# Attention's softmax divisor: the reciprocal moves from VectorE to GpSimd

## The chip, the cores and the metric

The kernel runs on one core of one Trainium2 chip. The metric is the device time of one execution in microseconds (us). The engines carry the profile's names: PE is TensorE (PEld its weight loads), DVE is VectorE, ACT is ScalarE, POOL is GpSimd, SP is SyncE.

## The reference, cut to what matters

The program is a small network of four blocks over 4 images of 256 tokens with 192 features: a selective scan, attention with a dense and a mixture-of-experts layer behind it, a second attention, and a layer that routes each token to one of 16 experts. The change lies in the two attentions. Each has 12 heads of width 16, and both end in the same arithmetic:

```python
attn = jax.nn.softmax(scores, axis=-1)
ctx = jnp.einsum('bhqk,bkhd->bqhd', attn, v).reshape(B, N, E)
x = x + ctx @ out_w.T + out_b
```

A softmax divides the exponentials by their sum. The kernel multiplies the unnormalised exponentials with the values first, and divides the 256 x 16 contexts of a head afterwards.

## The kernel before

All engines run programs written out by hand, which meet at semaphores. Nothing schedules them: what stands first in an engine's program runs first, and an instruction that waits holds all behind it on its engine.

An attention works through 12 groups `c` (4 images, each with 3 groups of 4 heads; `HT` is 3, `GROUPS` is 12). The first attention (stage 0) has the groups 0 to 11, the second (stage 1) the groups 12 to 23. In a group the 4 heads lie on 128 partitions, 32 apiece, and the 256 query tokens on the free dimension. The steps of one group, with their lines:

- PE makes queries and keys (`pair`, L1231), which ACT copies to SBUF (L627). PE makes scores (L1245), DVE takes the negated maximum over keys (L856), PE turns it (`fold`, L1253), and DVE adds it to the queries (L862).
- PE makes the turned scores (L1268), ACT takes the exponentials (L645), and PE multiplies them with the values (L1279). The values carry a column of ones, so row 16 of each head's 32 is the sum of the exponentials: the divisor.
- ACT copies the contexts from PSUM to `ctxu` (`context`, L638). DVE spreads each head's divisor over its 32 partitions (`divisor`: a stream shuffle into `den`, L868) and inverts it in place (L870). POOL multiplies `ctxu` with `den` into `ctxn` (`divide`, L457).
- After each third group PE projects one image (`project`, L1289) and DVE adds it to the residual (L875). In stage 1 DVE also begins the next norm there (L701 to L706), POOL raises the variances to the power of minus one half (`ln_rstd`, L414, 2 elements a partition, against a constant tile), and DVE applies it (L711).

`ctxu` and `den` have two buffers. `context(c)` on ACT and `divisor(c)` on DVE wait until `divide(c-2)` is done (semaphore `s_ctx`), and PE's turned scores of group c wait for `context(c-1)` (`s_ctxu`). In DVE's program `divisor(c-1)` stands ahead of the maximum of group c+2.

Of the kernel before, what the change touches and what calls it, by code (L numbers as in the profile page):

```python
# [11 lines left out]
F32 = mybir.dt.float32  # L12
# [3 lines left out]
ALU = mybir.AluOpType  # L16
# [3 lines left out]
P = 128  # L20
NB, IMG = 4, 16
SEQ = IMG * IMG
# [3 lines left out]
HC = C // 2  # L26
# [28 lines left out]
def program(nc, d, out):  # L55

    es = ExitStack()
    with es:
        def sb(name, shape, dt=F32, stack=es):
            return stack.enter_context(nc.sbuf_tensor(name, shape, dt))  # L60
# [56 lines left out]
        s_den, s_rden = sem("s_den"), sem("s_rden")  # L117
# [73 lines left out]
        qkT = sb("qkT", [P, QK, 2, SEQ], F32, sbk)  # L191
        nmx = sb("nmx", [P, 2, 2, P], F32, sbk)
        den = sb("den", [P, 2, SEQ], F32, sbk)
        ctxu = sb("ctxu", [P, 2, SEQ], F32, sbk)
        ctxn = sb("ctxn", [P, 2, HT, SEQ], F32, sbk)
        over = ExitStack()
# [200 lines left out]
        @block.gpsimd  # L397
        def _(pool):
            count = 0


            for ap, value in ((neghalf[:], -0.5), (xT[HC:HC + 1, 0, :], 1.0), (ones_row[:], 1.0), (dA[:, :, :, 0:1], 0.0), (xpad[:], 0.0)):
                if count:
                    pool.wait_ge(s_const, count)
                count += 1
                pool.memset(ap, value).then_inc(s_const, 1)

            def ln_rstd(n, q):

                pool.wait_ge(s_ln_var, norm_turn(n, q) + 1)  # L410
                if n == 0:
                    pool.wait_ge(s_const, 1)
                two = slice(2 * q, 2 * q + 2)
                pool.tensor_tensor(rstd[:, two], vare[:, two], neghalf[:, two], ALU.pow).then_inc(s_ln_rstd, 1)  # L414

            def ln_rstds(n, qs=range(NQT)):
                for q in qs:
                    ln_rstd(n, q)

            def times_c(k, g):  # L420
                i = NG * k + g
                if g == 0:
                    pool.wait_ge(s_crep, k + 1)
                pool.wait_ge(s_scan, 2 * (i + 1))
                up_to(pool, s_y, 2 * (i - NH + 1))

                pool.tensor_tensor(in_scan_order(hC[:, i % NH], k), as_scanned(hst[:, i % NH], k), as_scanned(Crep[:, k % 2], k),  # L427
                                   ALU.mult).then_inc(s_hc, 1)

            ln_rstds(0)  # L430
            pool.wait_ge(s_u, 1)
            pool.tensor_copy(uT[:].rearrange("p (b w h) -> p b w h", w=IMG, h=IMG),
                             u[:].rearrange("p (b h w) -> p b w h", h=IMG, w=IMG)).then_inc(s_uT, 1)
            for k in range(KD):
                for g in range(NG):
                    times_c(k, g)
                    if k + 1 < KD and g in (3, 4, 5, 6, 7):
                        {3: product, 4: d_rest, 5: rest, 6: d_low, 7: low}[g](pool, k + 1)
            ln_rstds(1)
            for qs in halves:  # L440
                ln_rstds(2, qs)
                ln_rstds(3, qs)

            pool.wait_ge(s_x1, 4)
            for ap, value in ((nmx[:], 0.0), (vaug[:], 0.0), (vaug[:, :, :, HD:HD + 1], 1.0), (lg8[:], NEG_PAD), (ones_e[:], 1.0), (mask[:, NT, :], 0.0),
                              (owners[:], 0.0), (xsT[HC:HC + 1, :, 0, :], 1.0), (hsT[HC:HC + 1, :, 0, :], 1.0)):
                pool.wait_ge(s_const, count)
                count += 1
                pool.memset(ap, value).then_inc(s_const, 1)
            pool.wait_ge(s_const, count)  # L450

            def divide(c):

                it = c // HT
                pool.wait_ge(s_rden, c + 1)
                up_to(pool, s_ao, it - 1)
                pool.tensor_tensor(ctxn[:, it % 2, c % HT, :], ctxu[:, c % 2, :], den[:, c % 2, :], ALU.mult).then_inc(s_ctx, 1)  # L457

            for c in range(GROUPS):
                divide(c)  # L460
            ln_rstds(4)
            ln_rstds(5)
            for c in range(GROUPS, 2 * GROUPS):
                if c % HT == 1 and c - HT > GROUPS:
                    ln_rstd(6, c // HT - 1 - NB)
                divide(c)
            ln_rstd(6, NB - 1)

            pool.wait_ge(s_slot, 1)
            pool.wait_ge(s_row, 1)  # L470
            pool.wait_ge(s_blank, 16)
            for t in range(NT):
                pool.indirect_dma_start(out=sorted_rows, out_offset=bass.IndirectOffsetOnAxis(ap=slot[:, t:t + 1], axis=0),
                                        in_=trows[:, t, :], in_offset=None).then_inc(s_sorted, 16)

            def bring_out(j, b):

                pool.wait_ge(s_ysc, j + 1)
                pool.indirect_dma_start(out=out, out_offset=bass.IndirectOffsetOnAxis(ap=xr[:, b, C:C + 1].bitcast(U32), axis=0),
                                        in_=ys[:, b, :], in_offset=None).then_inc(s_out[b], 16)  # L480

            for j in range(XT):
                bring_out(j, j % XB)
            for b in range(XB):
                pool.wait_ge(s_out[b], 16 * len(range(b, XT, XB)))
# [211 lines left out]
        def _(dve):  # L697
# [145 lines left out]
            def attention(st, src, dst, normed=None):  # L843

                if st == 0:
                    dve.wait_ge(s_const, 8)

                def values(q):
                    dve.wait_ge(s_v, 4 * st + q + 1)
                    dve.tensor_copy(vaug[:, 2 * q:2 * q + 2, :, 0:HD],  # L850
                                    ps[:, 7 if q == 0 else 4, 0:2 * C].rearrange("p (a h e) -> p a h e", a=2, h=HEADS)).then_inc(s_vaug_v, 1)

                def maximum(c):
                    dve.wait_ge(s_s, c + 1)
                    up_to(dve, s_fold, c - 1)
                    dve.tensor_reduce(nmx[:, c % 2].rearrange("p q (h e) -> p h q e", e=32)[:, :, :, HD],  # L856
                                      ps[:, 0:4, :].rearrange("p h (q k) -> p h q k", q=2), AX.X, ALU.max, negate=True).then_inc(s_mx, 1)

                def less_maximum(c):

                    dve.wait_ge(s_fold, c + 1)
                    dve.tensor_tensor(qkT[:, c % QK, 0, :], qkT[:, c % QK, 0, :], ps[:, 0, 0:SEQ], ALU.add).then_inc(s_q2, 1)  # L862

                def divisor(c):

                    dve.wait_ge(s_ctxu, c + 1)
                    up_to(dve, s_ctx, c - 1)
                    dve.stream_shuffle(den[:, c % 2, :], ctxu[:, c % 2, :], [HD] * 32).then_inc(s_den, 1)  # L868
                    dve.wait_ge(s_den, c + 1)
                    dve.reciprocal(den[:, c % 2, :], den[:, c % 2, :]).then_inc(s_rden, 1)  # L870

                def add_image(it):
                    dve.wait_ge(s_ao, it + 1)
                    b = it - st * NB
                    dve.tensor_tensor(dst[:, 2 * b:2 * b + 2, :], src[:, 2 * b:2 * b + 2, :],  # L875
                                      ps[:, projected_in(it), 0:2 * C].rearrange("p (a c) -> p a c", a=2), ALU.add).then_inc(s_attn, 1)
                    if normed is not None:
                        dve.wait_ge(s_attn, it + 1)
                        norm_stats(6, b, tiles(dst), 1e-5)

                first, end = st * GROUPS, (st + 1) * GROUPS
                values(0)
                values(1)
                for c in range(first, first + 2):
                    maximum(c)
                    less_maximum(c)
                for c in range(first, end):
                    if c > first:
                        divisor(c - 1)
                    if c + 2 < end:  # L890
                        maximum(c + 2)
                        less_maximum(c + 2)
                    if c % HT == 1 and c - HT > first:
                        add_image(c // HT - 1)
                    if normed is not None and c % HT == 2 and c - HT > first + 1:
                        norm_out(6, c // HT - 1 - st * NB, tiles(dst), tiles(normed))
                divisor(end - 1)
                add_image(end // HT - 1)
                if normed is not None:
                    norm_out(6, NB - 1, tiles(dst), tiles(normed))  # L900
# [694 lines left out]
```

## Time and profile before

| | |
|---|---|
| time, median of 3 runs | 746.8 us (746.36 to 748.08) |
| profiled execution, its own time | 751.56 us |
| its span | 749.8 us |
| busy: PE, DVE, ACT, POOL | 625.2, 440.0, 243.5, 221.7 us |
| stage 0, first divisor to last division | 305.5 to 376.2 us |
| stage 1, first divisor to last division | 593.4 to 664.8 us |

Times of a profile count from its span's start. The profiled execution lies outside the span of the three timed runs by some us, so sums are made against it and then set beside the median. The page slices the span in 40 pieces of about 19 us; POOL is nearly idle in the two attentions (its digits are 0 or 1 there), while PE is at 8 or 9.

### The profile page before, as it was taken

Reading aid. Unit: us, or ns where it says so; the run is one execution under the profiler, and the core shown is the slowest. Engines: PE = TensorE matmul, PEld = TensorE weight load, DVE = VectorE, ACT = ScalarE, POOL = GpSimd, SP = SyncE. Lnnn points to the kernel's source line nnn. Section 1 sums busy time; section 2 is a strip of 40 time slices with the busy share of each in tenths; the row PEclk is TensorE's granted clock in tenths of the full one; section 3 lists DMA queues with packets and bytes.
Section 4 is the critical chain, followed back from the end, with each engine's and each line's share of the span. In section 5 each row is a group of like instructions: output and inputs, shape, how many; then the busy total and the mean of one; then the engine's idle time right before and its main releaser. Section 6 shows DMA issues by size and latency. Waiting matters only on the chain.

```text
span 749.8 us, 8892 instructions
## 1 busy us (share of the span) xinstructions
PE 625.2 (83%) x3247; PEld 378.4 (50%) x3248; DVE 440.0 (59%) x734; ACT 243.5 (32%) x320; POOL 221.7 (30%) x165
## 2 busy tenths in 40 slices
PE   5767986897877677999899999999999899761896
PEld 2222322222222255666459576767578566551785
DVE  5479899989999785777513321000025578752453
ACT  2554545453422112344531411111211444420111
POOL 3105966957966532011101000000000011114244
PEclk9956999989999959999999999999999899975799
DMA  6020010110100025000079102020000000002453
GB/s 184 0 56 12 14 45 8 31 26 11 45 7 1 0 63 145 2 1 1 1 213 333 58 1 69 0 69 0 1 1 0 1 2 1 2 0 84 111 150 105
DMA packets 17505, 34.77 MB, mean 46 GB/s; under 512 B 3957, under 2 KB 12106, under 8 KB 17162
## 3 DMA queue, kind: packets, MB, share of 16 engines
q1 hardware_dynamic: 15850, 30.41, 14.7%
q0 software_dynamic: 1616, 3.84, 1.4%
q8 instruction: 25, 0.41, 0.2%
q14 instruction: 14, 0.11, 0.1%
HBM read 25.68 MB, written 8.37 MB: 45 GB/s over the span
## 4 chain that ended last, share of the span: by engine, by line
PE 56%; DVE 22%; issue 10%; POOL 5%; ACT 5%; DMA 2%; SPq 0%; DVEq 0%; POOLq 0%
PE ps L1344 14%; PE ps L1360 11%; DVE hst L798 7%; DVE ps L794 5%; PE ps L1231 5%; DVE nmx L856 3%; PE ps L1279 3%; PE ps L1268 3%; PE ps L1473 2%; ACT pT L645 2%; POOL hC L427 2%; PE ps L1289 2%; PE ps L1492 2%; PE ps L1169 2%; PE ps L1135 1%
## 5 line engine op out<-in xcount | busy, mean ns | idle before, releaser
L427 POOL TENSOR_TENSOR hC<-hst,Crep 128x1024 f32<-128x1024 f32 x48 | 113.4, 2365 | 77.1 <-DVE hst L798 72.6
L798 DVE TENSOR_TENSOR_SCAN hst<-dA,ps 128x512 f32<-128x512 f32 x96 | 117.2, 1221 | 7.0 <-ACT dA L581 0.9
L1169 PE MATMUL ps<-hC,gsum 128*96 128x512 f32 x192 | 101.7, 616 | 1.5 <-POOL hC L427 1.5
L414 POOL TENSOR_TENSOR rstd<-vare,neghalf 128x2 f32<-128x2 f32 x28 | 20.1, 719 | 231.8 <-DVE vare L706 231.7
L1344 PE MATMUL ps<-xT,ew 97*128 97x512 f32 x192 | 83.9, 592 | 0.0
L581 ACT ACTIVATE dA<-ps,negA 128x1020 f32<-128x1020 f32 x48 | 53.3, 1110 | 91.2 <-PE ps L1152 86.4
L966 DVE SCALAR_TENSOR_TENSOR xres<-ps,comb,xres 128x192 f32<-128x192 f32 x32 | 11.9, 413 | 111.8 <-PE ps L1360 111.8
L620 ACT ACTIVATE hid<-ps 128x512 f32<-128x512 f32 x60 | 35.5, 596 | 119.5 <-PE ps L1344 119.5
L794 DVE TENSOR_TENSOR ps<-ps,Brep 128x512 f32<-128x512 f32 x96 | 65.0, 677 | 7.7 <-PE ps L1163 7.6
L1163 PE MATMUL ps<-u_stk,sel 96*128 96x512 bf16 x96 | 39.5, 413 | 32.7 <-DVE hst L798 32.7
L1360 PE MATMUL ps<-ew,hid 128*128 128x192 f32 x384 | 65.0, 332 | 0.6 <-DVE xres L959 0.6
L1360 PEld LDWEIGHTS ps<-ew,hid 128*128 128x128 f32 x384 | 64.2, 194 | 2.4 <-issue 1.4
L457 POOL TENSOR_TENSOR ctxn<-ctxu,den 128x256 f32<-128x256 f32 x24 | 17.4, 726 | 148.7 <-DVE den L870 148.7
L645 ACT ACTIVATE pT<-ps 128x1024 f32<-128x1024 f32 x48 | 46.5, 1021 | 43.7 <-PE ps L1268 43.7
L856 DVE TENSOR_REDUCE nmx<-ps 128x8 f32<-128x2048 f32 x24 | 53.9, 2246 | 7.8 <-PE ps L1245 7.8
L1344 PEld LDWEIGHTS ps<-xT,ew 97*128 97x128 f32 x192 | 36.0, 189 | 42.9 <-issue 42.9
L1231 PE MATMUL ps<-xT,w_qk 97*128 97x256 f32 x192 | 52.3, 421 | 5.8 <-ACT pT L645 4.4
L1163 PEld LDWEIGHTS ps<-u_stk,sel 96*128 96x128 bf16 x96 | 9.6, 100 | 88.1 <-DVE hst L798 74.2
L1231 PEld LDWEIGHTS ps<-xT,w_qk 97*128 97x128 f32 x192 | 38.0, 207 | 18.6 <-ACT pT L645 10.8
L870 DVE RECIPROCAL den<-den 128x256 f32<-128x256 f32 x24 | 42.1, 1753 | 0.8
L1169 PEld LDWEIGHTS ps<-hC,gsum 128*96 128x96 f32 x192 | 33.5, 175 | 15.9 <-issue 7.0
L1279 PE MATMUL ps<-pT,vaug 128*32 128x256 f32 x384 | 26.6, 395 | 6.5 <-ACT pT L645 6.5
(215 smaller groups left out, 884.1 us busy)
## 6 DMA issues: line engine op xcount, KB each, us to landing
fw<-in_fw SPq DMA_DIRECT2D x2, 2688.0 KB, 20.6
sorted_rows<-in_blank_rows SPq DMA_DIRECT2D x1, 4427.5 KB, 36.7
ew<-in_ew SPq DMA_DIRECT2D x4, 672.0 KB, 5.9
d_stk<-d_parts SPq DMA_DIRECT2D x36, 64.0 KB, 2.0
u_stk<-u_parts SPq DMA_DIRECT2D x36, 64.0 KB, 2.0
ew<-in_ew SPq DMA_DIRECT2D x4, 576.0 KB, 7.0
xr<-sorted_rows SPq DMA_DIRECT2D x23, 96.5 KB, 2.0
xs<-sorted_rows SPq DMA_DIRECT2D x23, 96.0 KB, 2.1
```

The source lines that it names most:

```text
L427: pool.tensor_tensor(in_scan_order(hC[:, i % NH], k), as_scanned(hst[:, i % NH], k), as_scanned(Crep[:, k % 2], k), ALU.mult).then_inc(s_h ...
L581: act.activation(dA[:, i % 2, :, 1:SEQ], ps[:, 2:4, :].rearrange("p a (b t) -> p (a b) t", t=SEQ)[:, :, 1:SEQ], ACT.Exp, scale=negA[:, i:i ...
L645: act.activation(pT[:, c % 2, 2 * two:2 * two + 2, :], ps[:, 4 + 2 * two:6 + 2 * two, :], ACT.Exp).then_inc(s_p, 1)
L794: dve.tensor_tensor(ps[:, 4 + hf, :], ps[:, 4 + hf, :], Brep[:, k % 2, half], ALU.mult).then_inc(s_mul, 1)
L798: dve.tensor_tensor_scan(hst[:, i % NH, half], dA[:, i % 2, 2 * hf:2 * hf + 2].rearrange("p b t -> p (b t)"), ps[:, 4 + hf, :], 0.0, ALU.m ...
L856: dve.tensor_reduce(nmx[:, c % 2].rearrange("p q (h e) -> p h q e", e=32)[:, :, :, HD], ps[:, 0:4, :].rearrange("p h (q k) -> p h q k", q= ...
L1163: pe.matmul(ps[:, 4 + hf, :], sel[:, g % QG, :], rhs[:, 2 * hf:2 * hf + 2], start=True, stop=True).then_inc(s_rep_u, 1)
L1169: pe.matmul(ps[0:DI, hf, :], gsum[:, i % NG, :], hC[:, i % NH, hf * HALF:(hf + 1) * HALF], start=False, stop=(i == NBLK - 1), skip_group_c ...
L1231: ins = pe.matmul(ps[:, bank, i * SEQ:(i + 1) * SEQ], w_qk[0:rws, k, 2 * p + i, :], xT[0:rws, k, b * SEQ:(b + 1) * SEQ], start=(k == 0), s ...
L1279: ins = pe.matmul(ps[r:r + 32, 6, 0:SEQ], vaug[:, 2 * b + kt, 4 * p + h, :], pT[:, c % 2, h, kt * SEQ:(kt + 1) * SEQ], start=(kt == 0), st ...
L1344: ins = pe.matmul(ps[:, j % 4, :], a1[0:rws, c, m * P:(m + 1) * P], xT[0:rws, c, hf * HALF:(hf + 1) * HALF], start=(c == 0), stop=(c == 1))
L1360: ins = pe.matmul(dst, hid[:, m, t * P:(t + 1) * P], a2[:, m, :], start=(m == 0), stop=(m == MH - 1))
```

## The change

The reciprocal of `den` leaves DVE's program. POOL gets an instruction in its place, ahead of its multiplication: `den` to the power of minus one, element by element against a new constant tile `minus_one` of the same shape (128 x 256), which a memset fills once ahead of the first attention. The semaphores keep their names: POOL now waits for the shuffle (`s_den`), and then for its own power (`s_rden`).

```diff
@@ buffers
         den = sb("den", [P, 2, SEQ], F32, sbk)
+        minus_one = sb("minus_one", [P, SEQ], F32, sbk)
@@ POOL, constants
-                              (owners[:], 0.0), (xsT[HC:HC + 1, :, 0, :], 1.0), (hsT[HC:HC + 1, :, 0, :], 1.0)):
+                              (owners[:], 0.0), (xsT[HC:HC + 1, :, 0, :], 1.0), (hsT[HC:HC + 1, :, 0, :], 1.0), (minus_one[:], -1.0)):
@@ POOL, divide(c)
                 it = c // HT
+                pool.wait_ge(s_den, c + 1)
+                pool.tensor_tensor(den[:, c % 2, :], den[:, c % 2, :], minus_one[:], ALU.pow).then_inc(s_rden, 1)
                 pool.wait_ge(s_rden, c + 1)
                 up_to(pool, s_ao, it - 1)
                 pool.tensor_tensor(ctxn[:, it % 2, c % HT, :], ctxu[:, c % 2, :], den[:, c % 2, :], ALU.mult).then_inc(s_ctx, 1)
@@ DVE, divisor(c)
                     dve.stream_shuffle(den[:, c % 2, :], ctxu[:, c % 2, :], [HD] * 32).then_inc(s_den, 1)
-                    dve.wait_ge(s_den, c + 1)
-                    dve.reciprocal(den[:, c % 2, :], den[:, c % 2, :]).then_inc(s_rden, 1)
```

On DVE, in the loop of stage 0, a group's rows before (with the semaphores each waits for; `nmx` is the negated maximum, `qkT` the queries and keys):

```order
L868 STREAM_SHUFFLE den<-ctxu 128x256 [waits s_ctx,s_ctxu]
L870 RECIPROCAL den<-den 128x256 [waits s_den]
L856 TENSOR_REDUCE nmx<-ps 128x4x2 [waits s_fold,s_s]
L862 TENSOR_TENSOR qkT<-qkT,ps 128x256 [waits s_fold]
L875 TENSOR_TENSOR xa<-xa,ps 128x384 [waits s_ao]
```

and now (line numbers are those of the changed kernel, 1 to 3 higher):

```order
L871 STREAM_SHUFFLE den<-ctxu 128x256 [waits s_ctx,s_ctxu]
L859 TENSOR_REDUCE nmx<-ps 128x4x2 [waits s_fold,s_s]
L865 TENSOR_TENSOR qkT<-qkT,ps 128x256 [waits s_fold]
L876 TENSOR_TENSOR xa<-xa,ps 128x384 [waits s_ao]
```

The maximum now stands directly behind the shuffle. On POOL, from the norm of the stage between the attentions into stage 1, before:

```order
L414 TENSOR_TENSOR rstd<-vare,neghalf 128x2 [waits s_ln_var] x8
L457 TENSOR_TENSOR ctxn<-ctxu,den 128x256 [waits s_ao,s_rden] x4
L414 TENSOR_TENSOR rstd<-vare,neghalf 128x2 [waits s_ln_var]
L457 TENSOR_TENSOR ctxn<-ctxu,den 128x256 [waits s_ao,s_rden] x3
```

and now the same place, of which the pair L457, L460 stands four times ahead of the single L415 and three times behind it:

```order
L415 TENSOR_TENSOR rstd<-vare,neghalf 128x2 [waits s_ln_var] x8
L457 TENSOR_TENSOR den<-den,minus_one 128x256 [waits s_den]
L460 TENSOR_TENSOR ctxn<-ctxu,den 128x256 [waits s_ao,s_rden]
...
L415 TENSOR_TENSOR rstd<-vare,neghalf 128x2 [waits s_ln_var]
L457 TENSOR_TENSOR den<-den,minus_one 128x256 [waits s_den]
```

Each multiplication has a power of the same shape ahead of it, which waits for DVE's shuffle; the multiplication waits for the power of its own engine.

## Rows read from the trace of the kernel before

**Rows 1.** The page: engine totals, and its groups of instructions that are named below.
```profile
PE 625.2 (83%) x3247; PEld 378.4 (50%) x3248; DVE 440.0 (59%) x734; ACT 243.5 (32%) x320; POOL 221.7 (30%) x165
...
L427 POOL TENSOR_TENSOR hC<-hst,Crep 128x1024 f32<-128x1024 f32 x48 | 113.4, 2365 | 77.1 <-DVE hst L798 72.6
...
L457 POOL TENSOR_TENSOR ctxn<-ctxu,den 128x256 f32<-128x256 f32 x24 | 17.4, 726 | 148.7 <-DVE den L870 148.7
...
L870 DVE RECIPROCAL den<-den 128x256 f32<-128x256 f32 x24 | 42.1, 1753 | 0.8
```
**Rows 2.** Chain that ended last, one group of stage 0: start, us, what.
```profile
304.81 0.38 ACT ctxu L638
305.20 0.14 issue
305.33 1.18 PE ps L1268 x16
306.51 0.02 issue
306.53 1.03 ACT pT L645
307.57 0.04 issue
307.61 2.00 PE ps L1231 x8
309.61 1.04 PE ps L1279 x16
310.65 0.02 issue
310.68 0.38 ACT ctxu L638
```
**Rows 3.** Timeline, PE: the five folds (L1253) that waited for DVE's maximum.
```profile
360.20 0.44 PE L1253 MATMUL ps<-ident,nmx 128*128 128x128 f32 x2 [0.33 <-DVE nmx L856]
...
624.59 0.44 PE L1253 MATMUL ps<-ident,nmx 128*128 128x128 f32 x2 [0.82 <-DVE nmx L856]
...
630.42 0.44 PE L1253 MATMUL ps<-ident,nmx 128*128 128x128 f32 x2 [0.17 <-DVE nmx L856]
...
644.48 0.44 PE L1253 MATMUL ps<-ident,nmx 128*128 128x128 f32 x2 [0.82 <-DVE nmx L856]
...
650.31 0.44 PE L1253 MATMUL ps<-ident,nmx 128*128 128x128 f32 x2 [1.19 <-DVE nmx L856]
```
**Rows 4.** Line L414, POOL's power: duration ns min/median/max.
```profile
L414 POOL TENSOR_TENSOR rstd<-vare,neghalf x28: 688/715/762, 5.2 to 670.8; 128x2 f32<-128x2 f32 x28
```
**Rows 5.** Timeline: the last of these powers, and what stands around it.
```profile
670.53 0.17 DVE L706 TENSOR_SCALAR vare<-mv 128x2 f32<-128x2 f32 x1
...
670.77 0.69 POOL L414 TENSOR_TENSOR rstd<-vare,neghalf 128x2 f32<-128x2 f32 x1 [5.97 <-DVE vare L706]
...
671.50 0.67 DVE L711 TENSOR_SCALAR trows<-trows,mv,rstd 128x192 f32<-128x192 f32 x2 [0.80 <-POOL rstd L414]
```
**Rows 6.** Groups of POOL: two memsets that wait for their engine's instruction before.
```profile
L449 POOL MEMSET xsT<- 1x256 f32 x1 | 0.3, 306 | 0.1
L449 POOL MEMSET hsT<- 1x256 f32 x1 | 0.3, 306 | 0.1
```
**Rows 7.** Timeline: first reciprocal and division of stage 0, its last division, the projection.
```profile
305.97 1.75 DVE L870 RECIPROCAL den<-den 128x256 f32<-128x256 f32 x1
...
307.87 0.72 POOL L457 TENSOR_TENSOR ctxn<-ctxu,den 128x256 f32<-128x256 f32 x1 [21.80 <-DVE den L870]
...
375.49 0.72 POOL L457 TENSOR_TENSOR ctxn<-ctxu,den 128x256 f32<-128x256 f32 x1 [4.95 <-DVE den L870]
...
376.27 2.22 PE L1289 MATMUL ps<-w_o,ctxn 128*128 128x192 f32 x12
```
**Rows 8.** Timeline: the same of stage 1, and a norm beside a division.
```profile
593.89 1.75 DVE L870 RECIPROCAL den<-den 128x256 f32<-128x256 f32 x1
...
660.86 1.01 DVE L711 TENSOR_SCALAR trows<-trows,mv,rstd 128x192 f32<-128x192 f32 x2
661.02 0.73 POOL L457 TENSOR_TENSOR ctxn<-ctxu,den 128x256 f32<-128x256 f32 x1 [1.48 <-DVE den L870]
...
664.09 0.72 POOL L457 TENSOR_TENSOR ctxn<-ctxu,den 128x256 f32<-128x256 f32 x1 [2.34 <-DVE den L870]
...
664.86 4.17 PE L1289 MATMUL ps<-w_o,ctxn 128*128 128x192 f32 x12 [3.56 <-POOL ctxn L457]
```

## The prediction

> **What bounds the kernel now.** I read the page first: PE is the busiest engine, DVE comes next, and POOL has the most room (30% busy, [rows 1]). The reciprocal takes 24 x 1.753 = 42.1 us of DVE, and POOL's multiplication waits for it 148.7 us in all, but a wait of POOL costs nothing by itself. So the chain that ended last decides, read next for one group of stage 0 [rows 2]: ACT's copy of the contexts, PE's turned scores, ACT's first exponentials, PE's queries and keys, PE's values, and again the copy. From 304.81 to 310.68 a group takes 5.87 us, and neither DVE nor POOL stands in it. The reciprocal runs beside that ring. It reaches PE only where a fold waits for a maximum that stood behind it. The timeline of PE shows five of these waits, one in stage 0 and four in stage 1 [rows 3]. At the end of each stage PE's projection waits for the last division, and the last reciprocal lies before that [rows 7, 8].
>
> **What is removed.** With the reciprocal gone, the five waits shrink by at most their own length: 0.33 + 0.82 + 0.17 + 0.82 + 1.19 = 3.33 us. More isn't there, since the values ahead of each fold end when they end. At the ends of the two stages the reciprocal's 1.75 us is replaced by the power's time, which I call P. Everywhere else the removal is worth nothing: the ring of rows 2 hides it.
>
> **What is added.** One memset of 256 elements: 0.31 us by its neighbours [rows 6], before a gap of 21.8 us on POOL [rows 7], so free. And 24 powers of 128 x 256 on POOL, each with its multiplication behind it.
>
> P is the whole question, and the trace has this operation in one shape only: 128 x 2, in 688 to 762 ns [rows 4]. The multiplication gives what an instruction with two inputs costs on this engine without the power: 726 ns with 256 elements, 2365 ns with 1024 [rows 1], so (2365 - 726) / 768 = 2.13 ns an element and 726 - 256 x 2.13 = 180 ns fixed. A multiplication of 2 elements would by that take 0.18 us. The power takes 0.69 us where attention does it [rows 5]. Some 0.51 us is the power itself, and what it is decides:
>
> - It comes once an instruction. Then P = 0.726 + 0.51 = 1.24 us. The lowest bound is the multiplication itself, 0.73 us.
> - It comes with each element. Then an element costs 0.51 / 2 = 0.255 us, and P = 0.18 + 256 x 0.255 = 65.5 us. The highest bound counts nothing as fixed: 256 x 0.69 / 2 = 88.3 us.
>
> Is the 0.69 us real? Behind the last power, DVE's variance ends at 670.70 and its norm starts at 671.50; DVE stood idle 0.80 us [rows 5], so what waits does feel it. The Trainium skill ("Perfetto Trace Analysis", section GPSIMD Engine Instruction) says that GpSimd spans in a profile aren't reliable and are to be timed from start to start. By the idle time of DVE the trace agrees with the span here, and a sum from 0.80 us instead would put P at about 80 us, within the bounds.
>
> I take 65.5 us. The row of the same operation is nearest, and half a microsecond is much for a start-up that the multiplication hasn't got: its whole fixed part is 0.18 us. A power made of a long chain of dependent steps for each vector of one element, done one after the other, is the plainest reading. What speaks against it is that a loop over 256 elements may overlap what a loop over 2 can't.
>
> With P this long POOL bounds both attentions. A group takes P + 0.73 for the multiplication + 2 x 0.1, the gap of an instruction that waits for the one ahead of it on POOL [rows 6]: 66.4 us. POOL then runs without a break, because the buffers allow it: while it works on group c, `divide(c-1)` is done, so ACT may copy and DVE shuffle group c+1. All that PE, ACT and DVE do for a group (5.87 us) fits beside it.
>
> - Stage 0: the first power starts where the first reciprocal did, at 306.0. Twelve groups of 66.43 us are 797.2; the last division ends at 306.0 + 797.2 - 0.1 = 1103.1 instead of 376.2 [rows 7]. That is +726.9 us.
> - Stage 1: from 593.9 [rows 8], 797.2 us again, and three powers of the norm that stand between, 3 x 0.79 = 2.4: 1393.4 instead of 664.8. That is +728.6 us.
> - Ends: a projection after an idle PE took 4.17 us (stage 1) against 2.22 us (stage 0) [rows 7, 8]. In stage 0 PE will now have stood idle too: +2 us.
> - Beside POOL: a pair of norm instructions on DVE, with a multiplication of POOL beside it, lasted 1.01 us where another pair lasted 0.67, and ended about when the multiplication did [rows 5, 8]. If a power holds them likewise, the next shuffle comes after that power, and POOL waits for it once an image: three times about 1 us, +3 us.
>
> Sum: 751.6 + 726.9 + 728.6 + 2 + 3 = 2212.1 us against the profiled execution, which is 4.8 us above the median of the runs; so 2207 us. The saved 3.33 us doesn't show, since the folds no longer bound. For any P that bounds, the same sum is 635 + 24 P.
>
> **Rivals.**
> - *Powers that overlap.* The first elements pay the latency, later ones come closer. Then P lies anywhere from 5 to 55 us and POOL still bounds: 757 us at 5.1, 1115 us at 20, 1955 us at 55. For it: the row of 2 elements can't show an overlap. Against it: 0.51 us for 2 elements would have to be mostly filling, where the multiplication fills in 0.18 us.
> - *The cost comes once an instruction* (the other side: faster). P is 1.24 us, the group's POOL work 1.24 + 0.73 + 0.2 = 2.2 us, under the 5.87 us of the ring, and nothing of POOL is late. The folds give back 3.33 us, and each stage's end 1.75 - 1.24 = 0.51 us: 746.8 - 3.33 - 1.02 = 742.5 us. This wins as long as two ends cost less than the folds give, so below P = 1.75 + 3.33 / 2 = 3.4 us; POOL bounds from P = 5.87 - 0.93 = 4.9 us. For it: POOL's spare time. Against it: the same 0.18 us.
> - *The power costs about as other elementwise work on this engine.* Twice the reciprocal's 1.753 us [rows 1] is P = 3.5 us: under the ring, so the groups don't feel it, and the ends lose 2 x 1.75 = 3.5 us where the folds give 3.33. That is 747 us, no change. The Trainium skill ("GPSIMD Engine Reference", section Engine selection) has such a rule: elementwise work with two inputs is about twice as slow on GpSimd as on VectorE. The row speaks against using it here: 0.69 us for 2 elements is no multiplication's price.
>
> **Chances.** The forecast, P from 55 to 76 us: 0.45, with its own range of 1955 to 2450 us (635 + 24 P at both ends). Overlapping powers: 0.35. Once an instruction: 0.15. About twice the reciprocal: 0.05, of which 0.03 is no change and 0.01 each falls to either side. A measurement of this kernel tells 0.2% (1.5 us) from no change. Faster is 0.15 + 0.01 = 0.16, the same 0.03, slower 0.45 + 0.35 + 0.01 = 0.81. Leaving out the faster cases and the unchanged one would leave out 0.19 already, so the range reaches down to them, which widens it by little: 738 to 2450 us. It is wide because the trace bounds one unknown price no closer than that.
>
> **What would show it.** The line of the new power in the page after: its mean is P, and 635 + 24 P is the time. If POOL bounds, POOL's idle time in the attentions goes to almost nothing, the chain that ended last runs through the power, and the waits of ACT's copy or DVE's shuffle name POOL's multiplication. The waits of the folds (L1253) for the maximum should be gone in any case. A power under 4.9 us would make the forecast wrong, and the ring of rows 2 would then stand in the chain as before. A power between 5 and 55 us would leave the mechanism and take the size. If P is 65 us and the time isn't about 2200, the claim that POOL runs without a break is what failed.

## The result

The changed kernel takes 1625.7 us (median of 4 runs, 1623.5 to 1627.1) against 747.4 us for the kernel before: a ratio of 2.162 (95% interval 2.150 to 2.174). The forecast was 2207 us, in a range of 738 to 2450. So the direction and what slows the kernel (POOL's power bounds both attentions) were as forecast, and one term of the sum was too large: the price P of a power, which is 41.23 us and not 65.5.

The page after begins with the engine totals, the busy tenths of POOL in 40 slices (now of about 41 us each), and the shares of the chain that ended last:

```profile
PE 672.7 (41%) x3247; PEld 410.1 (25%) x3248; DVE 402.2 (25%) x710; ACT 243.2 (15%) x320; POOL 1210.5 (75%) x190
...
POOL 1278764499999999999910000599999999999924
...
POOL 64%; PE 21%; DVE 8%; issue 5%; ACT 1%; DMA 1%; SPq 0%; DVEq 0%; POOLq 0%; ACTq 0%
...
L457 POOL TENSOR_TENSOR den<-den,minus_one 128x256 f32<-128x256 f32 x24 | 989.5, 41229 | 40.8 <-DVE den L871 40.8
...
L641 ACT COPY ctxu<-ps 128x256 f32<-128x256 f32 x24 | 8.9, 372 | 690.0 <-POOL ctxn L460 688.3
```

Set beside [rows 1]: POOL went from 221.7 to 1210.5 us busy, and DVE lost 37.8 us, most of the reciprocal's 42.1. The two stretches of nines are the two attentions. The 24 powers alone take 989.5 us. ACT's copy of the contexts, which led the ring of [rows 2], now waits 688.3 us for POOL's multiplication.

The chain inside stage 0 and at its start (start, us, what), where [rows 2] had PE and ACT alone:

```profile
311.22 0.45 DVE den L871 x2
...
311.81 41.25 POOL den L457
353.06 0.07 issue
353.12 0.72 POOL ctxn L460
353.85 41.20 POOL den L457
395.04 0.07 issue
395.11 0.72 POOL ctxn L460
```

And the end of stage 1, which answers to [rows 8]:

```profile
1497.27 41.20 POOL den L457
1538.46 0.07 issue
1538.53 0.73 POOL ctxn L460
1539.26 0.04 issue
1539.31 4.21 PE ps L1290 x12
```

A group takes 41.99 us (353.80 to 395.79 from power to power): the power, the multiplication and almost nothing between them. By stages, from the start of the first shuffle to the start of the last projection, and from there to the first shuffle of stage 1:

| us | before | after |
|---|---|---|
| stage 0 | 70.77 | 504.53 |
| between the stages | 217.15 | 217.08 |
| stage 1 | 71.44 | 506.48 |

The two stages grew by 433.8 + 435.0 = 868.8 us. The profiled span grew by 1622.6 - 749.8 = 872.8 us. The rest is a start that came 5.7 us later in this execution (311.22 against 305.50), less 1.7 us behind the last projection. The change adds only its memset ahead of the first shuffle, and `pow_24` below, with the same memset, starts at 302.41; the kernel before varies by several us by itself (746.4 to 751.9).

What the copies wait for shows in the timeline of the third group: POOL's multiplication for the first group frees a buffer at 353.84, and the whole ring runs in the shadow of the next power.

```profile
353.12 0.72 POOL L460 TENSOR_TENSOR ctxn<-ctxu,den 128x256 f32<-128x256 f32 x1
353.80 41.23 POOL L457 TENSOR_TENSOR den<-den,minus_one 128x256 f32<-128x256 f32 x1
353.93 0.37 ACT L641 COPY ctxu<-ps 128x256 f32<-128x256 f32 x1 [32.11 <-POOL ctxn L460]
...
354.35 0.43 DVE L871 STREAM_SHUFFLE den<-ctxu 128x256 f32<-128x256 f32 x1
...
354.45 2.09 PE L1269 MATMUL ps<-qkT 32*128 32x256 f32 x16 [31.89 <-ACT ctxu L641]
```

The copy, the shuffle and PE's turned scores come at once after the release; the shuffled divisor is ready at 354.78, and POOL takes it up at 395.79, 41 us later.

### The profile page after: what moved, and what is told of

The parts are those of the page before. It is cut to its first block, busy times and chain, and to the rows that moved or that the text cites. A ratio compares the mean times of both kernels' runs of the same rounds, so it can differ in the third digit from the quotient of the medians.

```text
span 1622.6 us, 8893 instructions
## 1 busy us (share of the span) xinstructions
PE 672.7 (41%) x3247; PEld 410.1 (25%) x3248; DVE 402.2 (25%) x710; ACT 243.2 (15%) x320; POOL 1210.5 (75%) x190
## 4 chain that ended last, share of the span: by engine, by line
POOL 64%; PE 21%; DVE 8%; issue 5%; ACT 1%; DMA 1%; SPq 0%; DVEq 0%; POOLq 0%; ACTq 0%
POOL den L457 61%; PE ps L1345 6%; PE ps L1361 5%; DVE hst L801 3%; DVE ps L797 2%; PE ps L1474 1%; POOL ctxn L460 1%; POOL hC L428 1%; PE ps L1493 1%; PE ps L1170 1%; PE ps L1136 1%; PE ps L1128 1%; PE ps L1100 1%; PE ps L1290 1%; POOL rstd L415 0%
## 5 line engine op out<-in xcount | busy, mean ns | idle before, releaser
L457 POOL TENSOR_TENSOR den<-den,minus_one 128x256 f32<-128x256 f32 x24 | 989.5, 41229 | 40.8 <-DVE den L871 40.8
L1290 PE MATMUL ps<-w_o,ctxn 128*128 128x192 f32 x96 | 32.7, 529 | 436.8 <-POOL ctxn L460 436.8
L1269 PE MATMUL ps<-qkT 32*128 32x256 f32 x384 | 40.7, 556 | 405.5 <-ACT ctxu L641 405.5
L415 POOL TENSOR_TENSOR rstd<-vare,neghalf 128x2 f32<-128x2 f32 x28 | 20.3, 726 | 217.9 <-DVE vare L709 217.9
L1290 PEld LDWEIGHTS ps<-w_o,ctxn 128*128 128x128 f32 x96 | 29.1, 328 | 440.3 <-POOL ctxn L460 440.3
L1269 PEld LDWEIGHTS ps<-qkT 32*128 32x128 f32 x384 | 26.1, 268 | 412.8 <-issue 411.0
L641 ACT COPY ctxu<-ps 128x256 f32<-128x256 f32 x24 | 8.9, 372 | 690.0 <-POOL ctxn L460 688.3
```

The source lines that it names most:

```text
L457: pool.tensor_tensor(den[:, c % 2, :], den[:, c % 2, :], minus_one[:], ALU.pow).then_inc(s_rden, 1)
L1269: ins = pe.matmul(ps[:, 4 + h, kt * SEQ:(kt + 1) * SEQ], qkT[r:r + 32, c % QK, 1, kt * P:(kt + 1) * P], qkT[r:r + 32, c % QK, 0, :], start ...
L1290: ins = pe.matmul(ps[:, projected_in(it), q * C:(q + 1) * C], ctxn[:, it % 2, p, q * P:(q + 1) * P], w_o[:, p, :], start=(p == 0), stop=(p ...
```

## The experiments

### What a power costs: `ladder` and `ladder_parts`

The prediction had one shape of the power. The first experiment adds a ladder of widths on scratch tiles ahead of the first division.

```diff
+            rungs = [(n, lad_e, ALU.pow) for n in (1, 2, 3, 4, 6, 8, 12, 16, 24, 32, 64, 128, 256)]
+            rungs += [(64, lad_h, ALU.pow), (256, lad_h, ALU.pow)]
+            rungs += [(n, lad_e, ALU.mult) for n in (1, 2, 4, 16, 64, 256)]
+            for n, e, op in rungs:
+                pool.wait_ge(s_lad, steps)
+                pool.tensor_tensor(lad_out[:, 0:n], lad_in[:, 0:n], e[:, 0:n], op).then_inc(s_lad, 1)
+                steps += 1
```

> The kernel before, with 15 powers and 6 multiplications of rising width on scratch tiles, run by GpSimd ahead of the first division; each waits for the one before, and nothing else changes. Theory A, from the two widths at hand (0.72 us with 2 elements, 41.23 us with 256): every element costs (41.23 - 0.72) / 254 = 0.160 us, on 0.40 us that come once. So about 0.56 us with 1 element, 1.04 with 4, 1.68 with 8, 2.96 with 16, 5.5 with 32, 10.6 with 64, 20.8 with 128, 41.2 with 256. Theory B, the forecast's start-up of 0.18 us kept: the first elements cost 0.255 us each and later ones less, so 1.2 us with 4 elements, 2.2 with 8, and a slope that falls with the width. Theory C, whole blocks: the price moves in steps, the same for 1 to 4 elements. The exponent: minus one half costs what minus one does by A and B. Multiplications: 0.18 us + 2.1 ns an element.

Measured, the groups of the ladder's line by shape (busy us, mean ns of one, idle before). `lad_e` holds minus one, `lad_h` minus one half; widths that were also multiplied are left out, since the view puts them in one group:

```profile
L468 POOL TENSOR_TENSOR lad_out<-lad_in,lad_h 128x256 f32<-128x256 f32 x1 | 41.2, 41226 | 0.1
L468 POOL TENSOR_TENSOR lad_out<-lad_in,lad_e 128x128 f32<-128x128 f32 x1 | 20.8, 20780 | 0.1
...
L468 POOL TENSOR_TENSOR lad_out<-lad_in,lad_h 128x64 f32<-128x64 f32 x1 | 10.5, 10542 | 0.1
L468 POOL TENSOR_TENSOR lad_out<-lad_in,lad_e 128x32 f32<-128x32 f32 x1 | 5.4, 5426 | 0.1
L468 POOL TENSOR_TENSOR lad_out<-lad_in,lad_e 128x24 f32<-128x24 f32 x1 | 4.2, 4163 | 0.1
...
L468 POOL TENSOR_TENSOR lad_out<-lad_in,lad_e 128x12 f32<-128x12 f32 x1 | 2.3, 2268 | 0.1
L468 POOL TENSOR_TENSOR lad_out<-lad_in,lad_e 128x8 f32<-128x8 f32 x1 | 1.6, 1635 | 0.1
L468 POOL TENSOR_TENSOR lad_out<-lad_in,lad_e 128x6 f32<-128x6 f32 x1 | 1.3, 1322 | 0.1
...
L468 POOL TENSOR_TENSOR lad_out<-lad_in,lad_e 128x3 f32<-128x3 f32 x1 | 0.8, 848 | 0.1
```

And the first three powers, of 1, 2 and 3 elements (shortest, median and longest of them in ns, then when they ran):

```profile
L468 POOL TENSOR_TENSOR lad_out<-lad_in,lad_e x3: 555/708/848, 291.6 to 293.0; 128x1 f32<-128x1 f32 x1, 128x2 f32<-128x2 f32 x1, 128x3 f32<-128x3 f32 x1
```

From 3 to 256 elements the price is (41226 - 848) / 253 = 160 ns for each, on 848 - 3 x 160 = 0.37 us that come once. Every rung shown between lies within 1.5% of that line: 8 elements 1.65 by it and 1.635 measured, 32 elements 5.49 and 5.426. The second element already costs 708 - 555 = 153 ns. Theory A holds. There are no steps, and no overlap that grows with the width. Theories B and C fall. The exponent makes no difference. What the ladder can't tell is whether the elements run one after the other, or overlapped at a steady distance of 0.16 us behind a first one that takes 0.56: both give this line. The multiplications came out as the prediction had them at its end of the scale: 189 ns with 1 element, 194 with 2.

The second ladder asks whether partitions and values matter.

```diff
+            rungs = [(128, 0, 60, lad_e, 0), (64, 0, 61, lad_e, 0), (32, 0, 59, lad_e, 0), (16, 0, 58, lad_e, 0), (1, 0, 57, lad_e, 0),
+                     (128, 0, 56, lad_h, 0), (128, 0, 55, lad_h, 64), (128, 64, 54, lad_e, 0), (128, 128, 53, lad_e, 0), (128, 192, 52, lad_e, 0)]
```

> The kernel before, with ten powers of 52 to 61 elements a partition on scratch tiles ahead of the first division: on 128, 64, 32, 16 and 1 partitions, with the exponents 2.5 and 0 besides minus one, and with the bases 1, 1e-30 and 0 besides 3.7. Theory A: the price goes by the elements of a partition alone, 0.39 + n x 0.16 us: 60 elements 9.98 us, 61 10.14, 59 9.82, 58 9.66, 57 9.50, 56 9.34, 55 9.18, 54 9.02, 53 8.86, 52 8.70, whatever the partitions and the values. Rival: it goes by the work, so that 16 partitions cost an eighth, or easy values (an exponent of 0, a base of 1 or 0) are cheaper.

```profile
L471 POOL TENSOR_TENSOR lad_out<-lad_in,lad_e 128x60 f32<-128x60 f32 x1 | 9.9, 9926 | 0.1
...
L471 POOL TENSOR_TENSOR lad_out<-lad_in,lad_e 16x58 f32<-16x58 f32 x1 | 9.6, 9592 | 0.1
L471 POOL TENSOR_TENSOR lad_out<-lad_in,lad_e 1x57 f32<-1x57 f32 x1 | 9.4, 9430 | 0.1
L471 POOL TENSOR_TENSOR lad_out<-lad_in,lad_h 128x56 f32<-128x56 f32 x1 | 9.3, 9288 | 0.1
...
L471 POOL TENSOR_TENSOR lad_out<-lad_in,lad_e 128x52 f32<-128x52 f32 x1 | 8.7, 8650 | 0.1
```

One partition costs what 128 do (9.43 us with 57 elements, 9.93 with 60, where the line's 160 ns account for 0.48 of the 0.50 between them). An exponent of 2.5 costs what minus one does (128x56), and a base of 0 what 3.7 does (128x52). Of what was tried, only the width counts.

### POOL's rate or something else: `pow_48`, `add_only`

```diff
-                pool.tensor_tensor(den[:, c % 2, :], den[:, c % 2, :], minus_one[:], ALU.pow).then_inc(s_rden, 1)
+                pool.tensor_tensor(den[:, c % 2, 0:48], den[:, c % 2, 0:48], minus_one[:, 0:48], ALU.pow).then_inc(s_rden, 1)
```

> The same with 48 of 256 columns. By theory A the power takes 0.40 + 48 x 0.160 = 8.1 us, so a group takes 8.1 + 0.76 = 8.8 us of POOL, above the ring's 5.87: 12 x (8.8 - 5.87) = 35 us a stage, about 820 us, ratio 1.10. If something else than POOL's rate made the changed kernel slow (a wait that each group pays whatever the power's length), the time would not follow 24 us for each microsecond of the power between this run, the one with 24 columns and the whole change.

Measured 826.8 us, ratio 1.098 (1.092 to 1.104). The power takes 8.02 us:

```profile
L457 POOL TENSOR_TENSOR den<-den,minus_one 128x48 f32<-128x48 f32 x24 | 192.5, 8020 | 42.0 <-DVE den L871 42.0
```

Stage 0 takes 106.06 us here and 504.53 in the whole change: 398.47 us for 33.21 us of P, which is 12.0 for each microsecond, the number of groups. So between these two the time follows the power's length alone.

The other part alone: the reciprocal stays on DVE, and the power is added on scratch.

```diff
                 pool.wait_ge(s_rden, c + 1)
+                pool.tensor_tensor(powered[:], base[:], minus_one[:], ALU.pow).then_inc(s_pw, 1)
+                pool.wait_ge(s_pw, c + 1)
```

> The kernel before, with its reciprocal on VectorE, and the 24 powers of 128 x 256 added to GpSimd on a scratch tile ahead of each multiplication. Theory: POOL's rate alone made the changed kernel slow, and the removal of the reciprocal is worth nothing behind it. Then the time is the changed kernel's, 1625.7 us, plus 1.75 us a stage for the later start of the first power: about 1629 us, ratio 2.16 to 2.17. Rival: VectorE's order, with the maximum directly behind the shuffle, or the power's own wait for the shuffle, has a part in it: then it differs by more than 5 us.

Measured 1627.5 us, ratio 2.158 (2.144 to 2.171), the changed kernel's within the intervals. The stages tell it more finely: 506.31 us against 504.53, and 508.27 against 506.48, so 1.78 and 1.79 us more, one reciprocal each. Where POOL bounds, taking the reciprocal off DVE is worth its first instance in each stage.

### What the removal is worth: `no_inversion`, `pow_6`, `pow_24`

Without the power and without the reciprocal:

```diff
                 pool.wait_ge(s_den, c + 1)
-                pool.tensor_tensor(den[:, c % 2, :], den[:, c % 2, :], minus_one[:], ALU.pow).then_inc(s_rden, 1)
-                pool.wait_ge(s_rden, c + 1)
```

> The changed kernel without the power: the reciprocal is gone and nothing takes its place, so the contexts are multiplied with the divisor instead of divided by it (this part of the computation is left out). It shows what the removal is worth alone. The prediction's sum: the folds give back 3.33 us, and each stage's end 1.75 us: 746.8 - 3.33 - 3.5 = 740 us, ratio about 0.991. The rival: the ring of PE and ACT hides it all but the ends, 743 us, ratio 0.995.

The ratio is 0.994 (0.990 to 0.998). Stage 0 takes 70.53 us and stage 1 67.75, against 70.77 and 71.44: a gain of 0.24 + 3.69 = 3.9 us and not 6.8. The five waits of [rows 3] are gone, as expected, but their place is partly taken. Behind the fold that had waited 0.82 us at 624.59, PE now waits for ACT's copy:

```profile
620.44 0.44 PE L1252 MATMUL ps<-ident,nmx 128*128 128x128 f32 x2
621.10 1.15 PE L1267 MATMUL ps<-qkT 32*128 32x256 f32 x16 [0.21 <-ACT ctxu L639]
```

At the end of stage 0 the reciprocal was nearly hidden. PE's matmuls of the layer that follows (L1344) stand ahead of the last projection. From their start to the projection's it took 3.64 us before (372.63 to 376.27), and 3.54 here (369.77 to 373.31), so that end had 0.10 us to give. The fold of stage 0 that waited 0.33 us gave 0.13: from the second projection to the third it takes 16.96 us and not 17.09.

The same with a power that is nearly as cheap as the second rival had it, on 6 columns:

```diff
+                pool.tensor_tensor(den[:, c % 2, 0:6], den[:, c % 2, 0:6], minus_one[:, 0:6], ALU.pow).then_inc(s_rden, 1)
```

> The changed kernel with the power on 6 of 256 columns only (the rest stays uninverted, so that part of the computation is left out): P = 0.39 + 6 x 0.16 = 1.3 us, nearly the price of the prediction's second rival. That rival's sum gives 742.7 us, ratio 0.9945. Theory after the runs so far: stage 0's end was hardly waiting for the reciprocal (0.24 us), the folds of stage 1 give back less than their waits, and only stage 1's end counts the power: 3.9 us of the run without an inversion less 1.4 us, so about 744.3 us, ratio 0.997. In the trace, from the first shuffle to the last projection: stage 0 about 70.6 us (before 70.8), stage 1 about 69.1 us (before 71.4).

```profile
L457 POOL TENSOR_TENSOR den<-den,minus_one 128x6 f32<-128x6 f32 x24 | 31.7, 1322 | 108.7 <-DVE den L871 108.7
```

The ratio is 0.996 (0.992 to 0.999), the stages take 70.67 and 68.71 us: 2.8 us less than before. So the rival's other side exists: at 1.3 us a power the change would have been a little faster, by less than its sum said. The totals hardly tell it from no change, and can't tell 742.7 from 744.3 us; the stage times favour the second.

With 24 columns:

> The changed kernel with the power on the first 24 of 256 columns only (the other columns stay uninverted, so that part of the computation is left out). By theory A the power takes 0.40 + 24 x 0.160 = 4.2 us, with the multiplication about 5.0 us a group, under the 5.87 us of the ring: the groups don't feel it, the folds give 3.33 us and the ends lose 2 x (4.2 - 1.75) = 5 us: about 748 us, ratio 1.00. By theory B the power takes up to 6 us, POOL bounds and the time is about 775 us.

The ratio is 1.012 (1.006 to 1.017), where 1.00 was expected. The power takes 4.17 us, as theory A had it, and the groups inside the stages don't feel it: from the first projection of stage 1 to the second and the third it takes 19.26 and 16.97 us, to the hundredth what `no_inversion` takes. But the stages take 73.08 and 73.70 us, 2.3 us more than before each. In stage 0 that is the last power, 2.4 us longer than the reciprocal in its place: PE waits 2.38 us for the last division. In stage 1 the folds give back 2.3 us, and twice that is lost at the end, as POOL's timeline shows:

```profile
658.90 0.70 POOL L415 TENSOR_TENSOR rstd<-vare,neghalf 128x2 f32<-128x2 f32 x1 [1.47 <-DVE vare L709]
659.57 4.16 POOL L457 TENSOR_TENSOR den<-den,minus_one 128x24 f32<-128x24 f32 x1
663.81 0.72 POOL L460 TENSOR_TENSOR ctxn<-ctxu,den 128x256 f32<-128x256 f32 x1
664.49 4.16 POOL L457 TENSOR_TENSOR den<-den,minus_one 128x24 f32<-128x24 f32 x1
```

The last shuffle starts at 661.84, 3.1 us after the one before it (658.76), and its power can't start before 664.49. At the end of stage 1 the groups come closer together than the ring's 5.87 us, so POOL is late there from a lower price on.

The stages account for 4.6 us of a difference of about 8.7 between the medians. In the profiled execution, the shortest of the five, the stretch between the stages takes 220.31 us against 217.15, though no instruction was changed there. The clock granted to TensorE accounts for it. PE is busy for 98% of that stretch in both. The granted clock is 0.50 (1.2 GHz, the lower of two levels) for about 16.4 us of it here and 9.9 us before, and 1.00 (2.4 GHz) else. Half of the time at the lower level, 8.2 and 4.95 us, is what it costs; without it the two stretches are 212.1 and 212.2 us long. About 6 of the 16.4 us begin with the last projection, for which PE had waited, and which takes 4.21 us here and 2.22 before. The others (3.4 us around 424 us, 6.8 around 446) stand at no changed instruction, and the other runs have such spells too. How much of the 8.7 us belongs to the power stays open.

### An order that would keep the reciprocal: `max_first`

```diff
                 for c in range(first, end):
-                    if c > first:
-                        divisor(c - 1)
                     if c + 2 < end:
                         maximum(c + 2)
                         less_maximum(c + 2)
+                    if c > first:
+                        divisor(c - 1)
```

> The kernel before, with the reciprocal kept and only VectorE's order changed: each group's maximum and its addition stand ahead of the divisor of the group before, not behind it. Theory: what the removal gave inside stage 1 (0.16, 0.63 and 1.59 us between the projections of the run without an inversion) comes from the maximum no longer standing behind the reciprocal, so this order gives about the same: 2.4 us less, ratio 0.997; the ends stay as before. Rival: the divisor now comes later by the maximum and its wait, and the projection or the buffers wait for it: no change, or slower.

The ratio is 1.000 (0.996 to 1.004): no change. Stage 1 does gain 0.89 us between its first three projections (19.43 and 18.13 us, against 19.89 and 18.56), less than the 2.4 expected, and stage 0 loses 0.85 (19.33 and 17.88 against 19.27 and 17.09). Three waits of the folds are still there (0.33, 0.29 and 1.31 us), and the chain shows where the reciprocal went:

```profile
620.69 1.75 DVE den L870
622.45 0.42 DVE trows L875
622.87 0.14 issue
623.00 1.15 PE ps L1245 x16
```

It now stands ahead of the residual add (L875), for which PE's next scores wait. The reasoning was wrong in a plain way: in a loop, "maximum, then divisor" is "divisor, then the next maximum" one group later. The rival, that something waits for the later divisor, is what the trace shows.

## Why the prediction was right, and where it wasn't

- **The chain, and who would bound.** Right. POOL's two instructions are the chain in both attentions, and the ring of [rows 2] runs beside them.
- **P.** This term was mis-sized, and it is nearly the whole error: 24 x (65.5 - 41.23) = 582 us, where the forecast was 581 us too high. The step that failed is the split of 0.69 us. I gave the power the multiplication's fixed 0.18 us and the rest, 0.51 us, to two elements. The ladder shows 0.37 us once and 0.16 us an element. Two elements at 0.16 are less than half of the row, so a fixed part wrong by 0.19 us became a price wrong by 0.095 us an element, and 256 elements turned it into 24 us. The multiplication was no guide to the fixed part: with 2 elements it took 0.194 us, as I had it, and the power has some 0.19 us more that come once. That the cost comes with each element, as the likeliest case had it, is what the ladder shows; that they run one after the other isn't shown. Its own range, 1955 to 2450 us, missed, since its lowest P was 55 us (and its upper end was slightly misreckoned: 635 + 24 x 76 is 2459). That 1625.7 us lies inside the stated range is owed to its width, which took in the rivals.
- **The rival of overlapping powers** named the range that P fell into. Its mechanism isn't borne out as it stood: from the second element on, the price doesn't fall with the width. An overlap that is complete with the second element isn't excluded.
- **The rate.** With the measured P the sum 635 + 24 P, which is made for the median, gives 1624.5 us, and the median is 1625.7. That is closer than its parts were, and in part luck. Set against the profiled executions the sum is 4.8 us higher, 1629.3, where 1624.4 was measured: I took 0.2 us of gaps a group where 41.99 - 41.23 - 0.72 = 0.04 us are there (3.8 us too much), and 3 us for norms that hold DVE, which the trace doesn't show, and the late start of this execution (5.7 us) hides a part of that.
- **The ends.** The projection of stage 0 took 4.2 us, as that of stage 1 did before [rows 8]: PE had stood idle, and the granted clock was 0.50 from its start for 5.6 us. Yet between the stages nothing grew, as 6.5 us at 0.50 that the kernel before has ahead of stage 1 (from about 587 us) are missing in this execution. `add_only` has both, and 219.26 us between its stages instead of 217.15. So the term of 2 us was sound; such spells come and go between the runs, and that it doesn't show is luck.
- **The folds.** I said that their waits should be gone in any case. In the changed kernel two remain (0.86 us at 612.43, 0.69 at 1334.78), and cost nothing there.
- **The faster side.** The sum of the rival was too generous: 4.1 us at 1.3 us a power, where `pow_6` gave 2.8, and 6.8 us without a power, where `no_inversion` gave 3.9. The waits of 0.82 and 0.17 us between the first two projections of stage 1 gave 0.63 us, those of 0.82 and 1.19 before the third gave 1.59, stage 1's end gave 1.31 and stage 0's 0.10, where I had 1.75 for each. And the price from which the change stops paying lies lower than the 3.4 us that I had: by the stages it costs 4.6 us at 4.17 us a power, where my sum has 1.5. A straight line between `pow_6` and `pow_24` puts it at about 2.4 us, an estimate.
- **The rule of about twice VectorE's time** ("GPSIMD Engine Reference" of the Trainium skill, section Engine selection, where it stands for add, multiply and maximum) doesn't carry over to this operation: 41.23 us against 1.753 for the reciprocal of the same shape is 23.5 times.
- **The span as a time.** The warning of the Trainium skill ("Perfetto Trace Analysis", section GPSIMD Engine Instruction) to time GpSimd from start to start changes nothing here: 41.99 us from power to power, against 41.23 + 0.72 by the spans.

## What to carry to other kernels

A row of an operation at a tiny width can't be carried to a large one: two elements show a sum of a fixed part and a price, and 256 elements multiply whatever is wrong in the split. Where a change multiplies the width by a hundred, a ladder of a few widths in an idle corner of the kernel settles it. A float32 power on GpSimd costs 0.37 us + 0.16 us for each element of a partition here, so it suits per-token scalars (2 to 8 elements) and no tile; and an idle engine is a place for work only as long as its share of a group, taken where the groups stand closest, stays under their distance.

## What the runs showed of the hardware that I had not expected

The price of the power doesn't depend on the number of partitions (9.43 us for 1 x 57), nor on the exponents and bases that were tried. And a power of 41 us doesn't hold VectorE's norm for its length, while beside a memset of 3 us the norm lasts about as long as the memset. In the changed kernel a pair of norm instructions (L714), 0.67 us elsewhere [rows 5], takes 3.28 us beside the memset (3.27 us in the kernel before, beside the same memset), and 1.06 us at the start of a power:

```profile
286.85 3.28 DVE L714 TENSOR_SCALAR trows<-xa,mv,rstd 128x192 f32<-128x192 f32 x2 [0.30 <-POOL rstd L415]
...
287.35 2.98 POOL L450 MEMSET vaug<- 128x3072 f32 x2
...
1201.96 41.24 POOL L457 TENSOR_TENSOR den<-den,minus_one 128x256 f32<-128x256 f32 x1
1202.03 1.06 DVE L714 TENSOR_SCALAR trows<-trows,mv,rstd 128x192 f32<-128x192 f32 x2 [32.75 <-POOL rstd L415]
```

What holds the norm there, I didn't test.
